# Relation layers of a graph network: comparisons read the lane numbers from PSUM, one tile each

## The edit

A PSUM tile `lanes` of 128 x 128 float32 is filled once in each layer with a copy of the lane numbers. The comparisons that make `hotw` and `node` read it in place of `iota` in SBUF. For `node`, one instruction over four tiles becomes four, one for each tile. In layer 0 all banks of PSUM are in use, so `ps_r` has one buffer there, and TensorE waits until ScalarE has read the root product of the group before.

```diff
@@ -1603,7 +1603,7 @@
                     hT = [sb(f"hT{h}", [P, P], c=c) for h in range(2)]
                     yst = [sb(f"yst{h}", [P, 512], c=c) for h in range(2)]
                     ps_y = [psum(f"ps_y{h}", [P, 512], c=c) for h in range(2)]
-                    ps_r = [psum(f"ps_r{h}", [P, NR], c=c) for h in range(2)]
+                    ps_r = [psum(f"ps_r{h}", [P, NR], c=c) for h in range(1 if layer == 0 else 2)]
 
                 def part_of(e, g):
 
@@ -1620,6 +1620,8 @@
                 got = [sb(f"got{b}", [P, G, P], c=c) for b in range(DEEP)]
                 hotw = [sb(f"hotw{h}", [P, G, P], c=c) for h in range(2)]
                 ps_a = [psum(f"ps_a{h}", [P, G * P], c=c) for h in range(2)]
+                lanes = psum("lanes", [P, P], c=c)
+                s_lanes = sem("lanes_set", c)
                 s_got = [sem(f"rows_gathered{b}", c) for b in range(DEEP)]
                 if layer == 0:
                     inv = counts
@@ -1681,7 +1683,7 @@
                             e.activation(yst[h][:, :], ps_y[h][:, :], ACT.Copy).then_inc(s_ya, 1)
                             wait(e, s_root, g)
                             settle(e)
-                            e.activation(anext[:, bass.ds(m * P + quarter * NR, NR)], ps_r[h][:, :], ACT.Identity,
+                            e.activation(anext[:, bass.ds(m * P + quarter * NR, NR)], ps_r[h % len(ps_r)][:, :], ACT.Identity,
                                          bias=bl[:, 0:1]).then_inc(s_root, 1)
 
                         def group(g, i, b):
@@ -1730,7 +1732,7 @@
                             wait(e, s_prod, G0 + g - 1)
                             for k in range(G):
                                 tile = bass.ds(g * G + k, 1)
-                                ins = e.tensor_scalar(hotw[b % 2][:, k, :], iota[:, 0:P], loc[:, tile], wgt[:, tile],
+                                ins = e.tensor_scalar(hotw[b % 2][:, k, :], lanes[:, :], loc[:, tile], wgt[:, tile],
                                                       ALU.is_equal, ALU.mult)
                             ins.then_inc(s_hot, 1)
 
@@ -1748,8 +1750,10 @@
                                 h1 = b1 % 2
                                 tiles = bass.ds(g1 * G, G)
                                 wait(e, s_np, g1 - 1)
-                                e.tensor_tensor(node[h1][:, :, :], over_groups(iota[:, 0:P], P), over_width(loc[:, tiles], P),
-                                                ALU.is_equal).then_inc(s_node, 1)
+                                for k in range(G):
+                                    ins = e.tensor_scalar(node[h1][:, k, :], lanes[:, :], loc[:, bass.ds(g1 * G + k, 1)], None,
+                                                          ALU.is_equal)
+                                ins.then_inc(s_node, 1)
                                 wait(e, s_pick, g1 - 1)
                                 e.tensor_tensor(hott[h1][:, :, :], over_groups(iota[:, 0:R], R), over_width(typ[:, tiles], R),
                                                 ALU.is_equal).then_inc(s_hott, 1)
@@ -1770,12 +1774,14 @@
                                 wait(e, s_prod, g - 1)
                                 e.wait_ge(s_wgt, g + 1)
                                 for k in range(G):
-                                    ins = e.tensor_scalar(hotw[h][:, k, :], iota[:, 0:P], loc[:, bass.ds(g * G + k, 1)],
+                                    ins = e.tensor_scalar(hotw[h][:, k, :], lanes[:, :], loc[:, bass.ds(g * G + k, 1)],
                                                           weight[:, k:k + 1], ALU.is_equal, ALU.mult)
                                 ins.then_inc(s_hot, 1)
                             if last:
                                 add(*last)
 
+                        e.tensor_copy(lanes[:, :], iota[:, 0:P]).then_inc(s_lanes, 1)
+                        e.wait_ge(s_lanes, 1)
                         if layer == 0:
 
                             steps = [0]
@@ -1811,8 +1817,8 @@
                             _, quarter = part_of(e, g)
                             e.wait_ge(s_hT, g + 1)
                             wait(e, s_ya, g - 1)
-                            wait(e, s_root, g - 1)
-                            e.matmul(ps_r[h][:, :], wr[:, :], hT[h][:, bass.ds(quarter * NR, NR)], start=True, stop=True)
+                            wait(e, s_root, g if len(ps_r) == 1 else g - 1)
+                            e.matmul(ps_r[h % len(ps_r)][:, :], wr[:, :], hT[h][:, bass.ds(quarter * NR, NR)], start=True, stop=True)
                             e.matmul(ps_y[h][:, :], hT[h][:, :], wl[:, bass.ds(quarter * 512, 512)], start=True, stop=True)\
                              .then_inc(s_yp, 1)
 
```

## What the kernel has to compute

```python
def _fast_rgcn_layer(x, src, tgt, edge_type, W_r, root_r, bias_r):
    N, d = x.shape
    R = W_r.shape[0]
    seg = tgt * R + edge_type
    msg = x[src]
    agg = jax.ops.segment_sum(msg, seg, num_segments=N * R).reshape(N, R, d)
    cnt = jax.ops.segment_sum(jnp.ones_like(edge_type, dtype=x.dtype), seg, num_segments=N * R).reshape(N, R, 1)
    agg = agg / jnp.clip(cnt, 1.0, None)
    out = jnp.einsum('nrd,rdo->no', agg, W_r)
    return out + x @ root_r + bias_r
...
for i in range(3):
    x = _fast_rgcn_layer(x, src, tgt, edge_type, W[i], root[i], bias[i])
    if i < 2:
        x = jax.nn.relu(x)
```

## Baseline

| what | value |
|---|---|
| time, median of 3 runs | 10866.35 us (10858.64 to 10875.55) |
| the profiled execution | 10858.2 us, span 10856.5 us |
| PE busy | 7944.7 us (73%) |
| DVE busy | 6009.6 us (55%) |
| ACT busy | 3730.7 us (34%) |
| POOL busy | 6962.7 us (64%) |
| gathers of the relation layers (L1719) | 5,280; shortest 938 ns, median 944 ns, longest 1,659 ns |
| first and last of them start at | 3960.2 us and 10773.7 us |

### One profiled run, no edit

One profiled execution on the slowest core, in us unless ns is written; L12 is line 12 of the kernel. 1 busy time (PEld: TensorE's weight loads), 2 busy tenths in 40 slices (PEclk: granted clock), 3 DMA queues, 4 the chain that ended last, 5 costly groups with the idle time before them and its releaser, 6 DMA issues. The chain is left out here.

```text
span 10856.5 us, 242713 instructions
## 1 busy us (share of the span) xinstructions
PE 7944.7 (73%) x43444; PEld 5354.4 (49%) x43445; DVE 6009.6 (55%) x17919; ACT 3730.7 (34%) x11591; POOL 6962.7 (64%) x7270
## 2 busy tenths in 40 slices
PE   2688888888897977777777677777877555555554
PEld 2566677666675444444455444444444333333333
DVE  7877777877898356666666533333333233333332
ACT  4788888888001333333333322222222000000000
POOL 4577777777000027777777767777777577777775
PEclk8799999999997988888888777777677555555555
DMA  7433333332674554444444544444444411111115
GB/s 211 141 75 76 75 75 76 76 75 61 171 188 118 238 183 103 102 102 102 102 102 102 89 102 105 104 105 105 105 105 105 61 52 52 52 52 52 52 52 84
DMA packets 1044461, 1083.62 MB, mean 100 GB/s; under 512 B 470715, under 2 KB 801016, under 8 KB 1031603
## 3 DMA queue, kind: packets, MB, share of 16 engines
q0 software_dynamic: 225280, 456.18, 20.2%
q1 hardware_dynamic: 687892, 559.67, 17.1%
q10 hardware_dynamic: 131231, 67.13, 2.4%
HBM read 566.94 MB, written 521.79 MB: 100 GB/s over the span
## 5 line engine op out<-in xcount | busy, mean ns | idle before, releaser
L1719 POOL DMA_INDIRECT got<-relation_products,idx x5280 | 5056.4, 958 | 3001.3 <-issue 1413.5
L1827 PE MATMUL ps_a<-hotw,got 128*128 128x128 f32 x10560 | 2241.0, 378 | 1858.3 <-DMA got<-relation_products,idx 1712.5
L1827 PEld LDWEIGHTS ps_a<-hotw,got 128*128 128x128 f32 x10560 | 1907.4, 271 | 2379.0 <-issue 2379.0
L1167 POOL DMA_INDIRECT messages_by_src_block<-msg,pos x1760 | 1733.0, 985 | 622.3 <-issue 537.6
L1742 DVE TENSOR_TENSOR acc<-acc,ps_a 128x512 f32 x880 | 604.1, 686 | 1882.2 <-PE ps_a L1827 1881.9
L1816 PE MATMUL ps_y<-wl,hT 128*128 x1760 | 1401.3, 890 | 0.0
L1742 DVE TENSOR_TENSOR acc_odd<-acc_odd,ps_a 128x512 f32 x440 | 302.4, 687 | 1488.3 <-PE ps_a L1827 1484.5
L1733 DVE TENSOR_SCALAR hotw<-iota,loc,wgt 128x128 f32<-128x128 f32 x3520 | 984.9, 366 | 12.2 <-PEq L185 12.2
L237 PE MATMUL ps_a<-zerob,onesb 1*128 1x512 bf16 x1760 | 824.3, 468 | 102.0 <-issue 76.9
L1662 ACT ACTIVATE idx<-row 128x8 int32 (+1 forms) x666 | 138.5, 209 | 2177.0 <-PE ps_a L1827 2160.5
L1681 ACT ACTIVATE yst<-ps_y 128x512 f32<-128x512 f32 x880 | 525.4, 597 | 883.9 <-PE ps_y L1816 704.5
(11 more groups left out here) (257 smaller groups left out, 13060.0 us busy)
## 6 DMA issues: line engine op xcount, KB each, us to landing
relation_products<-yst SPq DMA_DIRECT2D x880, 256.0 KB
relation_products<-yst SPq DMA_DIRECT2D x100, 1024.0 KB, 3.9
got<-relation_products,idx POOLq DMA_INDIRECT x5280, 2.5
rec<-edges_by_dst_block SPq DMA_DIRECT2D x1760, 33.5 KB
msg<-messages_by_src_block SPq DMA_DIRECT2D x880, 64.5 KB, 1.9
msg<-messages_by_src_block ACTq DMA_DIRECT2D x880, 64.5 KB, 2.0
edges_by_dst_block<-rec SPq DMA_DIRECT2D x103, 536.0 KB, 3.7
messages_by_src_block<-msg,pos POOLq DMA_INDIRECT x1760
```

Source lines behind the costliest of these rows:

```text
L1167: e.indirect_dma_start(out=msgs, out_offset=bass.IndirectOffsetOnAxis(ap=pos[h][:, k:k + 1], axis=0), in_=msg[h][:, k, :], in_offset=None, ...
L1719: e.indirect_dma_start(out=got[b % DEEP][:, k, :], out_offset=None, in_=yrows, in_offset=bass.IndirectOffsetOnAxis(ap=idx[b // 2][:, at:at ...
L1827: mm = e.matmul(ps_a[h][:, bass.ds(slot[k], P)], got[b][:, k, :], hotw[h][:, k, :], start=False, stop=True, skip_group_check=True)
```

## On the chip

The edit saved 0.69% of the run time.

The changed kernel takes 10792.85 us (10791.54 to 10795.87), against 10867.31 us for the kernel before. The ratio is 0.9931, with a 95% interval of 0.9918 to 0.9943. The prediction was 10,793 us.

What follows compares the result with a forecast made beforehand. GpSimd, issuing gathers one after another, was taken as the bound; shorter gathers would give back 55 us in layer 0 and 18 us in layers 1 and 2, 73 us in all, for 10,793 us (range 10,755 to 10,850 us).

Steps and rivals of the forecast that it cites:

- GpSimd sets the pace: Three relation layers: GpSimd issues 5,280 gathers one after another, idle only about 0.3 us between two, hardly waiting for TensorE.
- The stalls follow VectorE's comparisons in SBUF, 55 us in layer 0 and 18 us in layers 1 and 2: Gathers starting inside `node` or `hotw` lengthen; ending that gives back 55 us in layer 0, 18 us in layers 1 and 2.
- One operand in PSUM is enough: `hotw` and `node`: a comparison with one operand in PSUM leaves GpSimd alone; no separate size given.
- the addition from `ps_a`: VectorE's accumulation from `ps_a`, which seems to leave GpSimd alone; the comparisons with a PSUM operand were expected to do likewise.
- VectorE has room for the added work: Layer 0: `node` 1.1 us for 0.69, `hotw` 0.1 us longer a group; 0.78 us idle a group ahead of `pick` absorbs it.
- The other side that was named: Layer 0: longer comparisons put VectorE on the path, `hotw` late by 0.2 us on 440 groups, no gain: about 10,950 us.
- The single root product buffer costs nothing: Layer 0, `ps_r`: no cost, as ScalarE empties the buffer about 2 us before TensorE writes it again.
- Cutting `node` into four: Layer 0, VectorE: four comparisons for each `node` in place of one, perhaps 1.1 us for 0.69 us.

## Afterwards

### Why the prediction was right, with one term mis-sized

The main cause of the measured gain is that GpSimd's gathers no longer wait for VectorE's comparisons, since these now read one operand from PSUM. The number that shows it best: with the weight-finding comparison of layer 0 (`node`) left as one instruction of 685 ns, and only its lane numbers moved from PSUM back to SBUF, the kernel went from 10811.4 to 10861.9 us on one chip, and the mean gather of layer 0 from 944 to 976 ns (3 of these 32 ns lie in the undisturbed gather, which differed between the two executions). What is left, 29 ns on 1,760 gathers, is 51 us, the difference in time.

The mechanism was forecast and held, but that the time came out within 1 us of the forecast (10,792.85 us for 10,793) is luck: the kernel before alone took 10857 to 10878 us in three comparisons.

- **GpSimd sets the pace.** This held. Before and after, its idle time in the relation layers is nearly all the 0.3 us between two gathers. The gathers became 74 us shorter in sum (5056.4 to 4982.8 us), and the kernel 74 us faster (10867.3 to 10792.9 us).
- **The stalls follow VectorE's comparisons in SBUF, 55 us in layer 0 and 18 us in layers 1 and 2.** Layer 0 became 55 us shorter, layers 1 and 2 together 16 us. The forecast for these two was 5 ns on each gather, rounded up from means of 948 and 949 ns against 944; 4.5 ns would have given the 16 us. One more comparison with both operands in SBUF, put into layers 1 and 2, made the kernel 174 us slower than its twin with one operand in PSUM.

  The Trainium skill has the rule on the page "SBUF — State Buffer", section "Who interferes with whom": VectorE's second pair of SBUF ports is also GpSimd's, a `tensor_scalar` that runs from SBUF to SBUF in the two-port mode takes it for the whole instruction, and two SBUF inputs keep off a GpSimd instruction that reads SBUF. The trace agrees that both kinds of comparison hold gathers up: gathers that met `hotw`, a `tensor_scalar` from SBUF to SBUF, lost 12 to 23 ns on average and those that met `node`, with two SBUF inputs, 171 ns, and with an operand in PSUM either loses 1 to 2 ns. It does not agree on the whole instruction. In layers 1 and 2 before, no gather that started within 0.08 us after a `hotw` comparison of 0.37 us did lost more than 0.02 us, and those that started 0.13 to 0.20 us after it lost 0.01 to 0.08 us. A gather undisturbed takes 0.94 us and a held one ends 0.82 us after the comparison, so by estimate it needs its turn 0.12 us after its start, and the first ones got it while the comparison still ran; for its early part the measurement decides. Whether `hotw` ran in the two-port mode no row shows.

  In the same section the page infers that descriptor generation isn't held up by `tensor_tensor`. Here the gather as a whole is: it ended 0.82 us after the comparison did. For this instruction the measurement decides.
- **One operand in PSUM is enough.** This was the assumption that carried most, and it was an analogy with the addition from `ps_a`. It held, for `hotw` and for `node`.
- **VectorE has room for the added work.** This held, though one term was too small. The four `node` comparisons take 1.12 us for the forecast 1.1, but `hotw` grew from 1.11 to 1.36 us a group, 0.25 us and not 0.1: from SBUF one took 366 ns, from PSUM 402. VectorE's idle time paid for it, and not ahead of `pick` alone, as forecast (0.78 us a group became 0.53), but ahead of the addition too (340.1 us for 369 additions before, 0.92 us a group; 187.8 us for 373 after, 0.50 us). The other side that was named, the longer comparisons handing TensorE its `hotw` late, was not in play: TensorE's wait for `hotw` shrank from 121.9 to 4.2 us in 1,900 us of layer 0.
- **The single root product buffer costs nothing.** Alone in the kernel before it gave a ratio of 1.0000 (0.9990 to 1.0009).
- **Cutting `node` into four** was counted only as a cost. It isn't needed for the gain: one instruction from PSUM gave the same 1,602 gathers in 2,000 us. It does help where both operands stay in SBUF: with both comparisons there and `node` cut, layer 0 made 1,587 gathers against 1,564, and the kernel took 10848.1 us against 10877.8. A gather waits for one instruction, and a short one lets it go sooner.

### What to carry to other kernels

Where GpSimd issues DMAs one after another and is the bound, compare the mean of the DMA instruction with its median, stage by stage. A mean above the median can be time that another engine takes, and the timeline then names it: look for the instruction whose end stands at a fixed distance before the end of the lengthened ones (here 0.82 us). Then give VectorE's instructions there one operand in PSUM, even if each gets a little slower, and where that can't be done cut the long ones into short ones; VectorE's own time costs nothing as long as it has idle time to pay with.

### What the runs showed of the hardware that was not expected

- The stall grows faster than the length of the VectorE instruction. In layer 0 before, gathers that met the 0.69 us `node` lost 171 ns on average and up to 510; those that met the four 0.37 us `hotw` lost 12 ns and up to 100. `hott`, 0.22 us with two operands in SBUF, cost 15 ns on average for the 61 gathers that met it. The reason can be read from the starts: of the gathers that met `node`, each that started 0.05 to 0.50 us after it did lost time (228 of them), while with `hotw` in layers 1 and 2 it was only those that started about 0.08 to 0.20 us after one of its four instructions.
- Taking a small stall away may enlarge another. Of two kernels with the single root buffer and `node` in SBUF, the one with `hotw` in SBUF had an excess of 39.3 us under `node` and 8.5 us under `hotw` in 2,000 us of layer 0; with `hotw` in PSUM it was 46.9 and 2.7 us, and the layer ran no faster (1,564 and 1,562 gathers). These are one execution of each, so how much of it is chance stays open.
- TensorE's granted clock in layer 0 fell from a mean of 0.85 to 0.78 of full speed (2.4 GHz; layer 2 runs at 0.50, which is 1.2 GHz, before and after), while its work stayed the same; the mean `ps_y` product took 875 ns and not 826 (4,300 to 6,200 us). It was 0.76 with only `hotw` read from PSUM, 0.79 with both comparisons in SBUF and `node` cut into four (these two with the single root buffer too), and 0.84 with only the root buffer changed. So it fell without any comparison from PSUM as well. TensorE isn't the bound, so it cost nothing here. What lowered it was not found.
- The median of a gather is 944 ns in five of the eight traces and 947 ns in the three others, and the kernels before with two root buffers and with one are on different sides (944 and 947 ns), though their ratio in time is 1.0000. What sets it was not found. Three ns on 5,280 gathers are 16 us, more than `hotw` cost in layer 1 or in layer 2, so small differences between runs are better read from the number of stalled gathers than from the time.
